# Six part pairs of a 16-head score in an order that makes each stack load one run of rows

**Trace summary.** How to read it: one execution, slowest core, us unless ns; L and a number is a source line. 1 busy time by engine, 2 the same in 40 slices (tenths; PEclk the granted TensorE clock), 3 DMA queues, 4 the chain that set the end, 5 groups by cost and what they waited for, 6 DMA issues and landing times. The chain is left out here.

```text
span 1533.4 us, 21396 instructions
## 1 busy us (share of the span) xinstructions
PE 1181.8 (77%) x7228; PEld 767.0 (50%) x7228; DVE 941.1 (61%) x1751; ACT 719.9 (47%) x990; POOL 448.1 (29%) x386
## 2 busy tenths in 40 slices
PE   5456666769999968888856379659999997279995
PEld 4300004612223228788855257536555553179995
DVE  6647775468787715466648457267777582546664
ACT  3289992406665644344412225263555342444551
POOL 2310000361111123502253404423555464440014
PEclk9667777959999997999987679879999998689998
DMA  4331701441130003433231421010000000453324
GB/s 126 97 89 43 175 0 34 155 93 31 32 62 2 1 1 93 142 82 110 83 121 41 133 69 49 1 56 0 1 1 1 1 1 0 130 166 101 111 84 145
DMA packets 94145, 102.21 MB, mean 67 GB/s; under 512 B 15449, under 2 KB 83946, under 8 KB 93274
## 3 DMA queue, kind: packets, MB, share of 16 engines
q1 hardware_dynamic: 85195, 81.93, 19.1%
q0 software_dynamic: 4752, 13.09, 2.4%
q10 hardware_dynamic: 4095, 5.82, 1.4%
HBM read 72.47 MB, written 28.21 MB: 66 GB/s over the span
## 5 line engine op out<-in xcount | busy, mean ns | idle before, releaser
L817 DVE TENSOR_REDUCE xaa_mx<-xaa_side 128x1 f32<-128x512 f32 x256 | 157.7, 681 | 38.5 <-PE xaa_side L677 37.5
L755 ACT ACTIVATE xaa_probs<-xaa_sc 128x1024 f32<-128x1024 f32 x128 | 127.5, 1023 | 110.2 <-PE xaa_sc L699 109.8
L1043 POOL TENSOR_TENSOR c_total<-c_total,c_probs 128x1024 f32<-128x1024 f32 x48 | 117.2, 2443 | 73.5 <-ACT c_probs L1172 72.2
L832 DVE SCALAR_TENSOR_TENSOR yaa_probs<-yaa_sc,yaa_lnb 128x1024 f32<-128x1024 f32 x64 | 78.0, 1223 | 61.1 <-ACT yaa_lnb L765 61.1
L677 PE MATMUL xaa_side<-xa_kst,xa_qst 96*128 96x512 bf16 x256 | 102.7, 418 | 11.8 <-PEq L344 6.1
L1172 ACT ACTIVATE c_probs<-c_sc 128x1024 f32<-128x1024 f32 x64 | 65.6, 1024 | 94.5 <-PE c_sc L1101 94.1
L699 PE MATMUL yaa_sc<-ya_qst,ya_kst 96*128 96x512 bf16 x128 | 53.1, 511 | 66.8 <-DVE yaa_probs L832 48.5
L699 PE MATMUL xaa_sc<-xa_qst,xa_kst 98*128 98x512 bf16 x256 | 91.6, 387 | 15.2 <-issue 13.0
L1206 DVE TENSOR_REDUCE c_mx<-c_side 128x1 f32<-128x512 f32 x128 | 83.6, 686 | 21.8 <-PE c_side L1069 21.7
L677 PEld LDWEIGHTS xaa_side<-xa_kst,xa_qst 96*128 96x128 bf16 x256 | 25.3, 99 | 98.8 <-DVE xaa_mx L817 81.7
L765 ACT ACTIVATE yaa_lnb<-yaa_lnb,yat_peak 128x1024 f32<-128x1024 f32 x64 | 73.5, 1148 | 2.1
(11 more groups left out here) (568 smaller groups left out, 3655.0 us busy)
## 6 DMA issues: line engine op xcount, KB each, us to landing
g_raw<-in_L_ffn_W SPq DMA_DIRECT2D x64, 256.0 KB, 3.5
f_raw<-in_L_ffn_w_gate SPq DMA_DIRECT2D x32, 128.0 KB, 2.3
f_raw<-in_L_ffn_w_up SPq DMA_DIRECT2D x32, 128.0 KB, 2.4
f_raw<-in_L_ffn_w_down SPq DMA_DIRECT2D x32, 128.0 KB, 2.4
xa_k_parts<-xap_kc SPq DMA_DIRECT2D x4, 768.0 KB, 3.5
xn<-f_sorted ACTq DMA_DIRECT2D x23, 130.0 KB, 2.2
f_sorted<-blank SPq DMA_DIRECT2D x1, 2944.0 KB, 16.0
g_rows<-g_sorted POOLq DMA_DIRECT2D x22, 130.0 KB, 2.5
```

What stands on the lines that cost most here:

```text
L755: nc.scalar.activation(probs[:, u % PR, 0:cols], sc[u % NS][:, 0:cols], ACT.Exp, scale=float(D) ** -0.5).then_inc(probs_ready, 1)
L817: ins = nc.vector.tensor_reduce(out=out[:, i // 2 % 4, i // 8, i % 2:i % 2 + 1], in_=ps[:, :], op=ALU.max, axis=AX.X)
L832: nc.vector.scalar_tensor_tensor(out=probs[:, u % PR, :], in0=sc[u % NS][:, :], scalar=3.0 + YAT_EPS, in1=lnb[:, u % 3, :], op0=ALU.add, o ...
L1043: nc.gpsimd.tensor_tensor(out, probs[:, (u - 1) % PR, :] if kt == 1 else out, probs[:, u % PR, :], ALU.add).then_inc(summed, 1)
```

**Old kernel.**

- time before, median of 3: 1531.51 us (1527.25 to 1533.62)
- profiled execution, its own time: 1535.16 us
- its span: 1533.4 us
- TensorE busy: 1181.8 us (77%)
- VectorE busy: 941.1 us (61%)
- ScalarE busy: 719.9 us (47%)
- GpSimd busy: 448.1 us (29%)
- DMA moved: 102.21 MB, mean 67 GB/s

**Task.**

```python
# L0_attn (self, "yat")                     # 16 heads, D = 16
dot    = einsum('bhqd,bhkd->bhqk', Qn, Kn)  # Q, K divided by their norms
scores = (1.0 + dot)**2 / (0.1 + (1.0 - dot))
attn   = scores / (sum(scores) + 1e-6)
# L0_xattn (cross, 1024 keys)
attn   = softmax(einsum('bhqd,bhkd->bhqk', q, k) / sqrt(16))
# L1_attn (rope, causal window of 128)
attn   = softmax(where(allowed, einsum('bhqd,bhkd->bhqk', q, k) / sqrt(16), -inf))
...
out    = einsum('bhqk,bhkd->bhqd', attn, V) # then the output projection
```

**Patch.** The six pairs stay the same set, but their order in the stacks changes: the k parts are written to DRAM in reverse order (low, middle, high), and the pairs are (q0,k2), (q1,k1), (q2,k0), then (q0,k1), (q1,k0), then (q0,k0). Each load then reads consecutive parts on both sides, and is written with parts and features merged into one axis of 48, 32 or 16 rows. The number of loads and their bytes are as before, as are the matmuls.

```diff
-Q_ROWS = (0, 0, 0, 1, 1, 2)
-K_ROWS = (0, 1, 2, 0, 1, 0)
-ROWS = D * len(Q_ROWS)
+RUNS = ((3, 0, 0), (2, 0, 1), (1, 0, 2))
+ROWS = D * sum(n for n, _, _ in RUNS)
...
         def part_of(chunk, part):
             b, which, k, c = chunk
-            return qc[:, part, b, k, :] if which == "q" else kc[:, part, b, k, c * 512:(c + 1) * 512]
+            return qc[:, part, b, k, :] if which == "q" else kc[:, PARTS - 1 - part, b, k, c * 512:(c + 1) * 512]
...
         at = 0
-        for n, part in ((3, 0), (2, 1), (1, 2)):
-            src = dram[0:n, :, 4 * g:4 * g + 4, :] if stack is m.kst else \
-                dram[part:part + 1, :, 4 * g:4 * g + 4, :].broadcast_to([n, D, 4, dram.shape[3]])
-            sp.dma_start(stack[at:at + D * n, 4 * g:4 * g + 4, :], src).then_inc(m.stack_in[g], 16)
+        for n, q_from, k_from in RUNS:
+            lo = k_from if stack is m.kst else q_from
+            sp.dma_start(stack[at:at + D * n, 4 * g:4 * g + 4, :],
+                         dram[lo:lo + n, :, 4 * g:4 * g + 4, :].rearrange("c d h t -> (c d) h t"))\
+                .then_inc(m.stack_in[g], 16)
             at += D * n
```

**Effect.** Change in run time: -2.3%.

The changed kernel takes 1495.91 us (median of 4 runs, 1494.66 to 1499.15), beside 1532.57 us for the kernel before (median of 4, 1527.25 to 1534.66). The ratio is 0.9767, with a 95% interval of 0.9746 to 0.9788: 36.7 us less, more than twice the 15 us that were forecast. The profiled execution spans 1494.9 us, 38.5 us less than before, so the two traces hold the whole difference.

The account below looks back on a forecast made before the run. The prediction took TensorE's waits for the first group's thinly spread loads at three attention starts as the limit; about 5.5, 5 and 4.5 us saved sum to 15 of 1531.5, giving 1516.5 us, between 1509 and 1525.

Parts of the forecast that it names:

- The engines that a load uses: Stack loads at the attention starts: an outer axis of 3 or 2 confines them to about three of sixteen DMA engines.
- The three starts: TensorE's waits for the first group of the stacks at the three 16-head attentions: about 5.5, 5 and 4.5 us go.
- One term of the working: First attention's load tail: 0.4 MB at 75 GB/s becomes about 1.5 us at 222 GB/s or more.
- The later groups are loaded behind the scores, where nothing waits for them: Loads of the stack groups after the first, in each attention: claimed to hold nothing up, so no gain counted.
- Crowding by the spread loads: Stage end: spread loads crowd the k parts' last store on all sixteen engines; about 1531 us, 0.12 for within half a per cent.
- The sum: Whole kernel: the savings at the three attention starts add to 15 us of 1531.5, giving 1516.5 us.

**Why the prediction was right about the starts and wrong about the time.**

**The main cause.** The q loads of the kernel before repeat a part with a broadcast axis of 3 or 2 outside, and while such loads run only a small part of the DMA engines is busy: the DMA share stands at 0.13 to 0.19 (53 to 75 GB/s) for microseconds while TensorE waits. With the broadcast and the part order kept and only the axis of 16 features put outside, the kernel took 1499.8 us beside 1532.35; the changed kernel took 1495.91 beside 1532.57. So what pays is the outer axis of the q loads, not the run of consecutive rows that the change gives them, which is one way of coming by it.

**The engines that a load uses (right in kind, too wide in reach).** The prediction read a share of 0.16 to 0.19 as about three engines of sixteen and blamed the outer axis of 3 or 2; the thin tails are gone in the changed kernel, where the share is 0.97 in one window of 2 us and 0.01 in the next. But it blamed all loads with such an axis, the k loads too. With every load's source written as 3, 2 or 1 parts by 16 features, as the k loads of the kernel before were, the changed kernel still took 1498.99 us: rows that follow one another at one step load as fast written as two axes as they do as one, so the form of the old k loads wasn't slow. That such rows reach the DMA as one axis would explain it; no view here shows that. The Trainium skill, "DMA: Bandwidth & Descriptors", section "Why a DMA increments its semaphore by 16 and not by 1", says that the number of engines is the largest up to 16 that divides the outermost count above 1 on both sides, as the instruction carries it. By that, 3 copies against 48 rows go to three engines and an outer 16 to sixteen; the shares of 0.19 before and 0.97 after agree.

**The three starts (right in size, but a second wait ends with them).** About 5.5, 5 and 4.5 us were forecast to go from TensorE's waits ahead of the three 16-head attentions, where the first group (four heads) of the stacks is loaded. The waits fell from 18.18 to 12.21, from 6.2 to 1.8 and from 17.70 to 12.55 us: 6.0, 4.4 and 5.2, or 15.6 in sum where 15 were forecast. One term of the working is small: its 0.4 MB take 1.8 us at 222 GB/s, and its 1.5 us would need 267 GB/s. With the outer axis changed in the first group's loads alone the three waits were 12.36, 2.1 and 12.2 us, and the kernel took 1516.24 us beside 1534.65. The prediction put these waits down to the loads; the last store of the k parts, next but one below, ended together with them.

**"The later groups are loaded behind the scores, where nothing waits for them" (wrong, and the step that failed).** No matmul before waited long for those groups in the second attention, but two small DMAs of 4 KB did. They carry the rows of maxima, two rows that are placed in the q stack to shift the softmax, and are issued after the loads of groups 1 to 3; the first score can't start without them. It took 11.55 us from their issue to the first score in the second attention, now 2.50; 5.38 us in the third, now 2.42. In the third the second group was late as well: TensorE waited 7.6 us for it, which the other limits of that stretch turn into 4.5 us of lead. These add 9.0 + 3.0 + 4.5 = 16.5 us, a term that the sum had put at nothing. With the outer axis changed in groups 1 to 7 alone the first start still waited 17.83 us, the rows of maxima needed 2.52 us in the second attention and 2.47 in the third, and the kernel took 1512.09 us beside 1534.65. The signs were in the profile before: TensorE stood 13.51 us ahead of the second attention's first score with no releaser named but "issue", while the DMA share was 0.13 to 0.16, the level of the tails at the starts.

**Crowding by the spread loads (feared, and the runs show the reverse).** The way to no gain was to be that loads on all engines delay the last store of the k parts, for which the end of the stage also waits. The sync engine's waits for this store fell instead, from 10.7, 12.5 and 10.2 us to 4.8, 8.1 and 4.8. With the outer axis changed in the first group's loads alone they were 4.9, 6.2 and 4.7 us; with it changed in groups 1 to 7 alone, 9.7, 12.3 and 9.5. So it was the old q loads that held the store up. At the first start of the kernel before, the last packet of the loads had moved by 80.2 us and that of the store by 80.6, so both held TensorE to nearly the same moment; no run shows what either would have cost alone.

**The sum.** 15.6 + 16.5 = 32.1 of the 38.5 us between the two profiled executions. The remaining 6.4 us lie in small pieces over the rest of the span, 3.2 of them between the second attention's first score and the third's start, beyond the wait there. No run ties them to a cause, and the runs of the kernel before differ by 7.4 us among themselves.

**What to carry to other kernels.**

Where a DMA reads a broadcast source, look at which axis is outermost: here the same copies cost 1532.35 us with 3 or 2 copies outside and 1499.8 us with them inside an axis of 16. The sign was a thin, flat DMA share (0.13 to 0.19) while an engine waited. Slow transfers here also cost what came after them and beside them: ahead of calling background loads free, look for the next small DMA that is issued behind them, for a store that the same stage awaits, and for idle time that is put down to "issue" while the DMA share is flat and low.

**What the runs showed that was not expected.**

- Two DMAs of 4 KB from the sync queue (the rows of maxima) hold up the first score by 11.55 us when the loads with few copies outside are still under way, and by 2.50 us when the DMA share is 0.01. The Trainium skill, "DMA: Bandwidth & Descriptors", section "Why a DMA increments its semaphore by 16 and not by 1", says that a copy from this queue that needs fewer than sixteen engines takes the lowest-numbered ones; by that, the rows of maxima, with an outer axis of 4 heads, share engines with a load of 3 copies. The two times fit this, but no view here names an engine, so it isn't shown.
- The backlog reaches the issuing engine. The view of tile xa_qst has the sync queue's 21 q loads of the second attention at 409 to 6146 ns each (median 644) before, and at 542 to 612 ns with the outer axis changed in groups 1 to 7 alone. In the changed kernel it is:

```profile
L516 SPq DMA_DIRECT2D xa_qst<-xa_q_parts x21: 308/421/423, 294.7 to 427.3; - x21
```

  The columns are shortest, median and longest issue in ns; none is held up any more.
- A source written as two axes of consecutive rows loads as fast as one merged axis: 1498.99 us beside 1495.91 us for the merged form, in runs whose ranges overlap (1495.38 to 1501.38 and 1494.66 to 1499.15).
